# Layer 0's expert rows: a sorted token list and gathers by index in place of a scatter into a zeroed array

**Profile.** One profiled execution on the slowest core, in us unless ns is written; L12 is line 12 of the kernel. 1 busy time (PEld: TensorE's weight loads), 2 busy tenths in 40 slices (PEclk: granted clock), 3 DMA queues, 4 the chain that ended last, 5 costly groups with the idle time before them and its releaser, 6 DMA issues.

```text
span 4123.8 us, 48898 instructions
## 1 busy us (share of the span) xinstructions
PE 3715.3 (90%) x17844; PEld 2102.5 (51%) x17844; DVE 2555.8 (62%) x6020; ACT 1743.3 (42%) x3213; POOL 1089.4 (26%) x1141
## 2 busy tenths in 40 slices
PE   8899999787999898889769999998999999999998
PEld 6577787345444444454335555655644444444432
DVE  4534333646888887797754444433577777777781
ACT  3344333232344334333423333322326766666667
POOL 0611110602555544454512222222110110010001
PEclk7999999888999899999879999999989999999999
DMA  4355554214666655565610000000000000000000
GB/s 157 133 194 197 198 201 151 81 45 117 188 193 194 210 153 173 175 206 173 192 49 3 0 1 0 1 0 21 1 1 1 1 1 1 17 6 1 1 1 21
DMA packets 96162, 356.71 MB, mean 86 GB/s; under 512 B 15441, under 2 KB 42721, under 8 KB 85937
## 3 DMA queue, kind: packets, MB, share of 16 engines
q0 software_dynamic: 57328, 301.90, 23.5%
q1 hardware_dynamic: 37504, 49.58, 3.6%
q10 hardware_dynamic: 1088, 2.10, 0.1%
HBM read 322.32 MB, written 31.20 MB: 86 GB/s over the span
## 4 chain that ended last, share of the span: by engine, by line
PE 64%; DVE 21%; ACT 6%; issue 4%; POOL 3%; DMA 1%; POOLq 0%; SPq 0%; ACTq 0%; DVEq 0%
PE ps L171 50%; PE ps L2425 6%; DVE pm L2609 4%; PE ps L1947 2%; DVE hacc L1590 2%; PE ps L1429 2%; DVE gathB L1606 2%; DVE mi L1548 2%; POOL xs_sorted L1147 1%; ACT P L2756 1%; DMA gathA<-in_tab,idx 1%; DVE fa L1856 1%; PE ps L2000 1%; DVE tm L1506 1%; DVE mx L1544 1%
## 5 line engine op out<-in xcount | busy, mean ns | idle before, releaser
L2609 DVE TENSOR_REDUCE pm<-ps 128x1 f32<-128x512 f32 (+3 forms) x1280 | 693.6, 601 | 148.7 <-PE ps L171 143.5
L2756 ACT ACTIVATE P<-ps 128x512 f32<-128x512 f32 (+3 forms) x1280 | 589.0, 548 | 217.3 <-PE ps L171 215.4
L1745 POOL DMA_INDIRECT gathB<-in_tab,idx x256 | 282.0, 1102 | 456.6 <-PE ps L1429 387.5
L2804 POOL TENSOR_SCALAR_AFFINE_SELECT P<-P 128x256 f32<-128x256 f32 x256 | 103.6, 408 | 922.7 <-ACT P L2756 918.2
L1745 POOL DMA_INDIRECT gathA<-in_tab,idx x256 | 272.8, 1066 | 225.2 <-DVE gte L1562 147.5
L171 PE MATMUL ps<-KS,QS 64*128 64x512 f32 (+3 forms) x1280 | 301.5, 422 | 17.3 <-DVE pm L2609 3.8
L2425 PE MATMUL ps<-P,Va 128*32 128x512 f32 (+3 forms) x2560 | 300.9, 542 | 11.4 <-POOL P L2804 6.0
L171 PE MATMUL ps<-QS,KS 64*128 64x512 f32 (+3 forms) x1280 | 285.7, 423 | 7.4 <-DVE xT L2562 4.4
L171 PE MATMUL ps<-f,K 128*128 128x512 f32 x1024 | 253.4, 399 | 13.9 <-POOL f L2205 11.4
L171 PEld LDWEIGHTS ps<-KS,QS 64*128 64x128 f32 x1280 | 138.5, 184 | 239.7 <-DVE pm L2609 84.9
L171 PE MATMUL ps<-WS,xn 128*128 128x512 f32 x512 | 238.5, 607 | 0.0
(11 more groups left out here) (369 smaller groups left out, 7104.3 us busy)
## 6 DMA issues: line engine op xcount, KB each, us to landing
xs_sorted<-zero SPq DMA_DIRECT2D x1, 9088.0 KB, 33.1
xs<-xs_sorted SPq DMA_DIRECT2D x71, 128.0 KB, 2.4
ys_sorted<-ys SPq DMA_DIRECT2D x71, 128.0 KB, 1.7
gathA<-in_tab,idx POOLq DMA_INDIRECT x256, 6.0
gathB<-in_tab,idx POOLq DMA_INDIRECT x256, 5.2
out<-xT SPq DMA_DIRECT2D x8, 512.0 KB, 3.1
xT<-in_x SPq DMA_DIRECT2D x4, 512.0 KB, 9.5
xT<-in_x ACTq DMA_DIRECT2D x4, 512.0 KB, 8.5
```

Of the source, the lines that this page charges most:

```text
L1745: pool.indirect_dma_start(out=(GA, GB)[half][:, h, :], out_offset=None, in_=d[f"tab{half}"], in_offset=bass.IndirectOffsetOnAxis(ap=idx[t ...
L2609: dve.tensor_reduce(pm[:, 2 * pr + hh, qt, c:c + 1], psx.tile("s", j, pr, qt, c, hh)[:, 0:w], AX.X, ALU.max).then_inc(*psx.emptied(PP.dve, ...
L2756: act.activation(P_[:, hh, off:BW], psx.tile("s2", j, n, kt, pr, hh)[:, off:BW], ACT.Exp).then_inc(*psx.emptied(MN.act, "s2", j, n, kt, pr ...
L2804: pool.affine_select(out=P_, in_=P_, compare_op=ALU.is_ge, fill=0.0, base=0, pattern=[[0, 2], [1, 128]], channel_multiplier=-1).then_inc(* ...
```

**Timings so far.**

- median of three executions: 4124.59 us (4122.82 to 4127.82)
- profiled execution, its own time: 4125.61 us
- its span: 4123.8 us
- TensorE busy: 3715.3 us, 90%
- VectorE busy: 2555.8 us, 62%
- ScalarE busy: 1743.3 us, 42%
- GpSimd busy: 1089.4 us, 26%
- mean granted clock of TensorE: 0.944

**Computes.**

```python
# layer 0: x = x + attn(xn) + ffn(xn), xn = layernorm(x); 4096 tokens of 256
def _L0_attn_ref(x, Wq, Wk, Wv, Wg, Wgk1, Wgk2, bgk2, Wo, g_norm_weight):
    ...
    gk = jax.nn.log_sigmoid(x @ Wgk1 @ Wgk2 + bgk2) / GATE_LOGIT_NORMALIZER
    ...
        def step(S, inp):
            q_t, k_t, v_t, g_t = inp
            S = S * jnp.exp(g_t)[:, None] + k_t[:, None] * v_t[None, :]
            return (S, q_t @ S)
    ...
def _L0_ffn_ref(x, Wr, W1, W2, W3):
    NUM_EXPERTS = 8
    TOP_K = 2
    xf = x.reshape(-1, C)
    gate_logits = xf @ Wr
    w, idx = jax.lax.top_k(gate_logits, TOP_K)
    w = jax.nn.softmax(w, axis=-1)
    comb = jnp.sum(w[:, :, None] * jax.nn.one_hot(idx, NUM_EXPERTS, dtype=w.dtype), axis=1)
    h = jnp.einsum('nc,ech->neh', xf, W1)
    g = jnp.einsum('nc,ech->neh', xf, W3)
    y = jnp.einsum('neh,ehc->nec', jax.nn.silu(h) * g, W2)
    out = jnp.einsum('nec,ne->nc', y, comb)
...
```

**Change tried.**

`xs_sorted`, its zeroing and the scatters go. The token rows are stored in order to `x_rows`, and each tile gathers its 128 rows from there by an indirect DMA with the indices in `tok`. `tok` is computed: a pair's place is split into a tile number `hi` and a row `lo`; for each of the 64 groups of 128 pairs VectorE writes marks, 1 where a column equals `lo` (128 x 128) and 1 where it equals `hi` (128 x 71), GpSimd multiplies the second by the token number, and TensorE adds up the 64 products of the two in one bank, in 8 batches of 8. The gate logits are handed to VectorE in four groups of 8 chunks, on banks of the other ring, instead of all at once. `BEFORE` goes from 60 to 12 (behind 8 new steps for the batches), and the weights of the weave from 1.8 : 1.0 to 1.4 : 1.0. The tile buffers become parts of one tensor, which the marks use first.

```diff
@@ -410,10 +410,17 @@
             fidx = sb("fidx", [128, TILES], U32)
-            zero = sb("zero", [128, 1, 256])
+            plo, phi = (sb(n_, [128, 2 * NC, 1]) for n_ in ("plo", "phi"))
+            idi = sb("idi", [128, NC], I32)
+            idt = sb("idt", [128, NC, 1])
+            tok = sb("tok", [128, TILES], U32)
 
             FW = [sb(f"FW{i}", [128, 2304]) for i in range(4)]
-            xs = [sb(f"xs{i}", [128, 256]) for i in range(NXS)]
-            xsT = [sb(f"xsT{i}", [128, 2, 128]) for i in range(2)]
-            sil = [sb(f"sil{i}", [128, 3, 128]) for i in range(2)]
-            hT = [sb(f"hT{i}", [128, 3, 128]) for i in range(2)]
-            ys = [sb(f"ys{i}", [128, 256]) for i in range(3)]
+            moe_ = sb("moe", [128, 256 * (NXS + 2 + 3 + 3 + 3)])
+
+            def part(at, n):
+                return moe_[:, at:at + n]
+
+            xs = [part(i * 256, 256) for i in range(NXS)]
+            ys = [part((NXS + i) * 256, 256) for i in range(3)]
+            xsT = [part((NXS + 3 + i) * 256, 256).rearrange("p (a b) -> p a b", a=2) for i in range(2)]
+            sil, hT = ([part((NXS + 5 + k) * 256 + i * 384, 384).rearrange("p (a b) -> p a b", a=3) for i in range(2)] for k in (0, 3))
             ph.close()
@@ -424,4 +431,7 @@
             F2 = [f[:, 1536:2304].rearrange("p (k c) -> p k c", k=3) for f in FW]
-            XS = nc.dram_tensor("xs_sorted", (TILES * 128, 256), F32).ap()
+            XR = nc.dram_tensor("x_rows", (T, 256), F32).ap()
             YS = nc.dram_tensor("ys_sorted", (TILES * 128, 256), F32).ap()
+            HOT = 8
+            lo1, hi1 = ([part(at + i * HOT * n, HOT * n).rearrange("p (a b) -> p a b", a=HOT) for i in range(2)]
+                        for at, n in ((0, 128), (2 * HOT * 128, TILES)))
             qh, kh = [QK[:, i, :] for i in range(2)], [QK[:, 2 + i, :] for i in range(2)]
@@ -429,3 +439,3 @@
 
-            W0, ZERO, SCAT = load("w0"), load("zero"), load("scatter")
+            W0, ROWS = load("w0"), load("rows")
             XSL, FWL = [load(f"xs{i}") for i in range(NXS)], [load(f"fw{i}") for i in range(4)]
@@ -445,3 +455,3 @@
 
-            BEFORE, AFTER = 60, 20
+            BEFORE, AFTER = 12, 20
 
@@ -451,3 +461,3 @@
             def weave_layer(attn, experts):
-                weave((attn, 1.8), (experts, 1.0))
+                weave((attn, 1.4), (experts, 1.0))
 
@@ -460,16 +470,8 @@
                 sp.dma_start(vec[:, :], d["vec0"]).then_inc(*W0.tick("vec0"))
-                sp.wait_ge(*FF.dve.has("zero"))
-                sp.dma_start(XS.rearrange("(i p) c -> p i c", p=128), zero[:, :, :].broadcast_to([128, TILES, 256])).then_inc(
-                    *ZERO.tick("zero"))
-
-                def sorted_in(i):
-                    sp.wait_ge(*FF.pe.has("xT", i - NXS))
-                    sp.dma_start(xs[i % NXS][:, :], XS[i * 128:(i + 1) * 128, :]).then_inc(*XSL[i % NXS].tick(i))
-
-                sp.wait_ge(*SCAT.total())
-                for i in range(NXS - 1):
-                    sorted_in(i)
+                for k in range(4):
+                    c, e = 9 * k, min(9 * k + 9, NC)
+                    sp.wait_ge(*FF.act.has("rows", (e - 1) // 2 * 2))
+                    sp.dma_start(XR[c * 128:e * 128, :].rearrange("(c p) k -> p c k", p=128),
+                                 FW[k][:, 0:(e - c) * 256].rearrange("p (c k) -> p c k", k=256)).then_inc(*ROWS.tick(k))
                 for i in range(TILES):
-                    if i + NXS - 1 < TILES:
-                        sorted_in(i + NXS - 1)
                     sp.wait_ge(*FF.dve.has("y", i))
@@ -628,5 +630,6 @@
                 pe.wait_ge(*W0.total())
-                gates = psf.fill("gate", keep=True)
-                pe.wait_all(psf.freed("gate"))
                 for c in range(0, NC, 2):
+                    if c % 8 == 0:
+                        gates = psa.fill("gate", c // 8)
+                        pe.wait_all(psa.freed("gate", c // 8))
                     p = psf.fill("rows", c)
@@ -639,5 +642,6 @@
                     for i in range(2):
-                        m = chain(pe, gates[:, (c + i) * 8:(c + i + 1) * 8], [(tokens(c + i)[:, k, :], Wr[:, k, :]) for k in range(2)])
-                m.then_inc(*FF.pe.tick("gate"))
-                psf.unkeep("gate")
+                        m = chain(pe, gates[:, (c + i) % 8 * 8:((c + i) % 8 + 1) * 8],
+                                  [(tokens(c + i)[:, k, :], Wr[:, k, :]) for k in range(2)])
+                    if c % 8 == 6:
+                        m.then_inc(*FF.pe.tick("gate", c // 8))
 
@@ -651,2 +655,15 @@
                 pe.matmul(p[:, 256:512], onef[:, :], flat, start=True, stop=True, skip_group_check=True).then_inc(*FF.pe.tick("rank"))
+                yield
+
+                p = psf.fill("tok", keep=True)
+                pe.wait_all(psf.freed("tok"))
+                for b in range(2 * NC // HOT):
+                    pe.wait_ge(*FF.dve.has("marks", b))
+                    pe.wait_ge(*FF.pool.has("marks", b))
+                    for m in range(HOT):
+                        q = pe.matmul(p[:, 0:TILES], lo1[b % 2][:, m, :], hi1[b % 2][:, m, :], start=b == 0 and m == 0,
+                                      stop=b == 2 * NC // HOT - 1 and m == HOT - 1, skip_group_check=True)
+                    q.then_inc(*FF.pe.tick("marks", b))
+                    yield
+                psf.unkeep("tok")
                 yield from delay(BEFORE)
@@ -853,15 +870,17 @@
 
-                dve.wait_ge(*FF.pe.has("gate"))
-                dve.tensor_copy(lg[:, :, :].rearrange("p a b -> p (a b)"), psf.tile("gate")[:, 0:256]).then_inc(
-                    *psf.emptied(FF.dve, "gate"))
-                own()
-                for c in range(NC):
-                    i = dve.max(m8[:, c, :], lg[:, c, :])
-                i.then_inc(*FF.dve.tick("m8"))
-                own()
-                for c in range(NC):
-                    i = dve.max_index(ix[:, c, :], m8[:, c, :], lg[:, c, :])
-                i.then_inc(*FF.dve.tick("ix"))
+                for g in range(NC // 8):
+                    cs = range(8 * g, 8 * g + 8)
+                    dve.wait_ge(*FF.pe.has("gate", g))
+                    dve.tensor_copy(lg[:, 8 * g:8 * g + 8, :].rearrange("p a b -> p (a b)"), psa.tile("gate", g)[:, 0:64]).then_inc(
+                        *psa.emptied(FF.dve, "gate", g))
+                    own()
+                    for c in cs:
+                        i = dve.max(m8[:, c, :], lg[:, c, :])
+                    i.then_inc(*FF.dve.tick("m8", g))
+                    own()
+                    for c in cs:
+                        i = dve.max_index(ix[:, c, :], m8[:, c, :], lg[:, c, :])
+                    i.then_inc(*FF.dve.tick("ix", g))
                 dve.tensor_tensor(w8[:, 0, :], m8[:, :, 1], m8[:, :, 0], ALU.subtract).then_inc(*FF.dve.tick("w0"))
-                dve.wait_ge(*FF.dve.has("ix"))
+                dve.wait_ge(*FF.dve.has("ix", NC // 8 - 1))
                 dve.tensor_copy(ixf[:, :, :], ix[:, :, 0:2].rearrange("p c s -> p s c")).then_inc(*FF.dve.tick("ixf"))
@@ -928,4 +947,26 @@
 
+                hi, lo, flat = phi[:, :, 0], plo[:, :, 0], posf[:, :, :].rearrange("p s c -> p (s c)")
+                dve.tensor_scalar(hi, flat, 1 / 128, 63.5 / 128, ALU.mult, ALU.subtract).then_inc(*FF.dve.tick("hi0"))
+                own()
+                dve.tensor_scalar(hi, hi, 12582912.0, None, ALU.add).then_inc(*FF.dve.tick("hi1"))
+                own()
+                dve.tensor_scalar(hi, hi, 12582912.0, None, ALU.subtract).then_inc(*FF.dve.tick("phi"))
+                own()
+                dve.scalar_tensor_tensor(out=lo, in0=hi, scalar=-128.0, in1=flat, op0=ALU.mult, op1=ALU.add).then_inc(
+                    *FF.dve.tick("plo"))
+
             def dve_moe(dve):
                 dve_places(dve)
+                yield
+                for b in range(2 * NC // HOT):
+                    ms = slice(b * HOT, (b + 1) * HOT)
+                    dve.wait_ge(*FF.dve.has("plo"))
+                    dve.wait_ge(*FF.pe.has("marks", b - 2))
+                    dve.tensor_tensor(hi1[b % 2], iot[:, None, 0:TILES].broadcast_to([128, HOT, TILES]),
+                                      phi[:, ms, :].broadcast_to([128, HOT, TILES]), ALU.is_equal).then_inc(*FF.dve.tick("hi", b))
+                    dve.tensor_tensor(lo1[b % 2], iot[:, None, :].broadcast_to([128, HOT, 128]),
+                                      plo[:, ms, :].broadcast_to([128, HOT, 128]), ALU.is_equal).then_inc(*FF.dve.tick("marks", b))
+                    yield
+                dve.wait_ge(*FF.pe.has("marks", 2 * NC // HOT - 1))
+                dve.tensor_copy(tok[:, :], psf.tile("tok")[:, 0:TILES]).then_inc(*psf.emptied(FF.dve, "tok"))
                 yield from delay(BEFORE)
@@ -969,3 +1010,2 @@
             def dve(dve):
-                dve.memset(zero[:, :, :], 0.0).then_inc(*FF.dve.tick("zero"))
                 dve.memset(onef[:, :], 1.0)
@@ -974,2 +1014,3 @@
```

(33 more changed lines are left out.)

**Estimate beforehand.** TensorE was taken to bound layer 0, where attention and expert tiles are woven in fixed order. The terms -14 - 3 - 4 - 9 + 15 + 8 gave -7 us, so 4118 us, range 4101 to 4138.

**After the run.** Change in run time: +0.39%.

The change makes the kernel slower: 4136.04 us (4130.17 to 4146.25) against 4120.1 us (4112.58 to 4127.82), ratio 1.0039 with a 95% interval of 1.0028 to 1.0051, about +16 us. These are ten executions of each kernel; the 4124.59 us of the table before was the median of three. The profiled execution of the changed kernel took 4134.5 us, with a span of 4132.7 us. The span before was 4123.8 us, so the two profiled executions lie 8.9 us apart, less than the medians.

What follows compares the result with a forecast made beforehand.

Steps and rivals of the forecast that it cites:

- -30 us for what goes or starts earlier: Layer 0's gains in the prediction: -14 and -3 ahead of the first tile, -4 at the expert indices, -9 at the end.
- +23 us for the list: Layer 0's added costs in the prediction: +15 for the 64 products and +8 for TensorE's wait for VectorE's placement.
- forecast -4: TensorE's 5.4 us wait for the expert indices shrinks as they are found by group: -4 us.
- forecast -14: Tiles begin after about 15 attention steps instead of 33, filling most of 16 us of idle before the first tile: -14 us.
- forecast -3: Ahead of the first tile, the clock no longer drops with the 7.5 us wait: -3 us.
- the forecast guessed -9: End of layer 0: fewer attention steps run alone, combine thinner among them; -9 us, a third of 26 us of idle.
- The products, forecast +15 us: 64 list products on TensorE, two passes each, 7.5 us for 64 passes, so 128 passes take 15: +15 us.
- The wait for the first marks, forecast +8 us: First products stand ahead of the attention's decays; TensorE waits for VectorE's placement, roughly 89 to 99 us: +8 us.
- mostly behind those products: VectorE's marks, eight times about 1.9 us, were to run mostly behind TensorE's list products.
- The rival named in the forecast: VectorE's 15 us of marks delay the first attention block one for one, tail gives nothing: about 4139 us; slower overall 0.23.

**Why the prediction was wrong.**

The main cause of the measured outcome: the making of the token list, which costs 46 us. It holds TensorE for 26.3 us of products, mostly at half clock, and for 23.5 us of waits for the marks, while the first block of the attention stands behind it in the fixed order. With its marks and products left out, and all the rest of the change kept, the kernel took 4088.71 us, 0.72% under the kernel before; with them it is 0.39% above. The forecast was 7 us faster, as a sum of -30 us for what goes or starts earlier and +23 us for the list.

- **The gains, -30 us, were right in their sum.** Without the list the kernel was 29 us faster than before. The wait of 5.4 us ahead of the rank product is down to 0.2 us (forecast -4), and without the list the first attention output came 3.8 us earlier (108.4 us for 112.2). The wait of 7.5 us for the first tile's rows is gone, and between 130 and 189.5 us TensorE was busy 59.2 us with the list and 55.2 without it, for 43.5 before (forecast -14); the granted clock there was 0.91 and 0.97, for 0.92 before (forecast -3), so with the list that gain did not come. For the tail as a whole the forecast guessed -9; there the waits for VectorE's sums of two results fell from 26.8 to 21.4 us. How much of the 29 us is the tail's was not measured by itself, so the match of the sum doesn't prove its terms; but with the weave's weight put back from 1.4 to 1.8, tiles starting at about the same attention step, the kernel took 4155.2 us, 23 us more.
- **The products, forecast +15 us, took 26.3 us.** The pass was sized at full clock, and that size was right: the last batch took 1.74 us for 16 passes, 109 ns each. Nearly all others ran at half clock, 3.66 us for a batch that was wholly at it. The profile before showed the clock at 0.53 from 89 to 99 us, just where the products were to stand, and the sum took the rate of another place. On the clock itself, the Trainium skill (TensorE: Matmul & The Clock Gate, "Part 1: The HAM clock gate") says that it is set by how busy the engine has been recently: half when it idled, full when it was busy. The trace agrees only in part. In TensorE's wait from 80 to 91 us the clock was 1.00 to 83 us and 0.50 from 84 us on; but from 60 to 76 us it was 0.50 too, and TensorE was busy all 16 us, with transposes and 8-column products.
- **The wait for the first marks, forecast +8 us, was 11.1 us, and further waits of 12.4 us were put at nothing.** This is the step that failed most. The first wait held about 8 us in which VectorE found the places of the pairs, as forecast, and then the first mark (0.76 us) and GpSimd's factor (2.06 us), which the sum had left out. VectorE's marks took 17.5 us for a forecast 15, but the forecast had them "mostly behind those products", and they were not. VectorE makes the next marks in the same fixed order in which it waits for the attention's decays, and those stood behind the products on TensorE: each engine waited for the other in turn. That there are only two buffers of marks mattered little: VectorE waited 1.3 us in all for one to come free.
- **What counts is the whole time that the list takes of TensorE, at work or waiting.** The table has it for each kernel with a list at the new weights, beside what the list costs in layer 0. That cost is the time from the start of VectorE's last step of finding the places (87.8 to 96.5 us from kernel to kernel) to the start of the last attention output (888.4 to 904.2 us), less the 761.0 us that it takes without the list.

| kernel | products | waits for marks | sum | cost in layer 0 |
|---|---|---|---|---|
| the changed kernel | 26.3 us | 23.5 us | 49.8 us | 49.5 us |
| the list 8 expert steps later | 25.3 us | 15.2 us | 40.5 us | 41.4 us |
| 9 of the 64 products | 5.3 us | 34.3 us | 39.6 us | 38.1 us |
| marks made for two batches of eight | 23.1 us | 17.2 us | 40.3 us | 37.3 us |
| without GpSimd's factor | 26.9 us | 18.4 us | 45.3 us | 46.7 us |

- **No single part explains it.** The sum and the cost agree within 3 us in all five, and taking one part away gave back about 12 us at most, since waits or products remained. Over the whole program these kernels were about 5, 7, 16 and 4 us faster than the changed one, in the order of the table. The kernel with the 16 us gained only 0.8 us more in layer 0 than the one with the 7, and the change and its variants differ in no other layer, so the rest of that difference stays unexplained. At full clock the 128 passes would take about 14 us for 26.3 (an estimate, from the 109 ns of the last batch), so some 12 us of the products' time are the clock's. How much of the whole loss is due to it was not separated, since no run changed the clock alone.
- **The rival named in the forecast, marks that hold up the first attention block one for one, about 4139 us, came within 3 us of the measured 4136 by luck.** It had a delay of 15 us and no gain in the tail. Measured were a list that costs 46 us and gains of 29; the first attention output came 40 us late, of which 27 were regained by the end. And VectorE's marks are not what costs most: with three quarters of them left out, 37 us of the cost in layer 0 remained.

**What to carry to other kernels.**

In a fixed interleaving of two programs, a short serial computation that crosses three engines should be priced by its whole chain at the place where it stands, with the clock that the rows show there, not by the busy time of its instructions. Count on the engine that the other program needs next both its work and its waiting: a part taken out of such a chain (four fifths of the products' time, most of the marks, GpSimd's hop) came back in part as waiting, and moving the whole a few steps later saved some 5 us of 46. Test the parts of a change apart: this one held a gain of 29 us and a loss of 46. And where a change touches one layer alone, read small differences at the end of that layer too, since the medians of the whole program moved by several us that the layer did not show.

**What the hardware showed that was not expected.**

TensorE's clock fell to half and stayed there while the engine was busy all the time: from 60 to 76 us in the changed kernel (0.50) and from 50 to 76 us before (26.00 us busy of 26, 0.51), in work made of 128x8 products and transposes. Yet the same kind of work had run at full clock up to 50 us before and up to 59 us in the changed kernel; a 128x8 product took 246 ns then and 344 ns after. GpSimd took 2.06 us to multiply 128x568 elements in place, nearly three times as long as VectorE's comparison of the same shape (0.75 us in the median).
